# A convolution that leaves its tokens in raster order, token norms by bn_stats, and one pipeline stage less

**Trace summary.** The page is one execution under the profiler, slowest core; times in us unless marked ns, Lnnn a source line. Parts: engine busy times, 40 slices in busy tenths (PEclk is TensorE's granted clock), DMA queues, the critical chain, the costliest instruction groups (busy, mean ns, idle before and its releaser), DMA issues. The chain is left out here.

```text
span 1241.8 us, 18297 instructions
## 1 busy us (share of the span) xinstructions
PE 1188.2 (96%) x5774; PEld 931.4 (75%) x5774; DVE 1028.0 (83%) x2090; ACT 925.4 (75%) x1845; POOL 890.3 (72%) x807
## 2 busy tenths in 40 slices
PE   3799999999999999999999999999999999899996
PEld 3578788888878878888788888888887887566663
DVE  1688888888888888888888888888888888559995
ACT  1677878888787878788787878878787876537774
POOL 3377878777777777777787877777777777236773
PEclk7899999999999999999999999999999999859995
DMA  9124434444444534302444444444344440000111
GB/s 213 33 77 113 117 102 111 119 123 108 102 125 114 119 102 106 98 1 51 102 119 113 125 102 102 127 117 113 102 118 112 125 104 1 1 1 21 27 27 32
DMA packets 88556, 112.64 MB, mean 91 GB/s; under 512 B 25595, under 2 KB 75276, under 8 KB 88460
## 3 DMA queue, kind: packets, MB, share of 16 engines
q1 hardware_dynamic: 87196, 107.32, 34.2%
q0 software_dynamic: 1264, 4.15, 1.2%
HBM read 57.96 MB, written 53.48 MB: 90 GB/s over the span
## 5 line engine op out<-in xcount | busy, mean ns | idle before, releaser
L305 ACT ACTIVATE hidden<-hidden,shift,scale 128x256 f32<-128x256 f32 x864 | 430.7, 539 | 182.8 <-DVE shift L433 182.8
L487 POOL TENSOR_TENSOR scale<-power,half_power 128x6 f32<-128x6 f32 x144 | 190.8, 1325 | 181.9 <-DVE power L424 180.4
L439 DVE TENSOR_TENSOR g_l<-hidden,g_h 128x512 fp32r<-128x512 f32 x432 | 294.1, 681 | 2.9 <-ACT g_h L315 2.7
L418 DVE BATCH_NORM_STATS2 stats<-hidden 128x6 f32<-128x512 f32 x432 | 283.8, 684 | 0.2 <-PE hidden L565 0.2
L315 ACT CAST g_h<-hidden 128x512 fp32r<-128x512 f32 x432 | 253.5, 587 | 21.8 <-ACT hidden L305 0.4
L493 POOL TENSOR_TENSOR xb_hl<-xb,xb_hl 64x512 fp32r<-64x512 f32 x144 | 187.1, 1300 | 71.5 <-DVE shift L433 44.9
L498 POOL TENSOR_TENSOR xa_l<-xa,xa_h 128x512 fp32r<-128x512 f32 x144 | 188.8, 1311 | 11.3
L577 PE MATMUL switched<-g_h,w2a_h 128*128 128x512 f32 x432 | 173.1, 401 | 5.8 <-ACT g_h L315 3.6
L586 PE MATMUL switched<-g_l,w2b 128*128 128x512 f32 x432 | 172.5, 399 | 0.4
L578 PE MATMUL switched<-g_h,w2a_l 128*128 128x512 f32 x432 | 171.7, 398 | 0.0
L584 PE MATMUL switched<-g_h,w2b 128*128 128x512 f32 x432 | 171.5, 397 | 0.0
(11 more groups left out here) (133 smaller groups left out, 1916.2 us busy)
## 6 DMA issues: line engine op xcount, KB each, us to landing
swap<-new_a SPq DMA_DIRECT2D x64, 512.0 KB, 2.8
xa<-swap SPq DMA_DIRECT2D x128, 192.0 KB, 3.3
swap<-new_b SPq DMA_DIRECT2D x64, 256.0 KB, 3.5
xb<-swap SPq DMA_DIRECT2D x64, 192.0 KB, 4.0
xa<-swap SPq DMA_DIRECT2D x64, 128.0 KB, 3.5
xb<-swap SPq DMA_DIRECT2D x64, 64.0 KB, 3.7
tok<-in_x_dram SPq DMA_DIRECT2D x32, 96.0 KB, 3.4
out_dram<-o SPq DMA_DIRECT2D x32, 96.0 KB, 2.3
```

The lines of the kernel that those rows point to most:

```text
L305: nc.scalar.activation(hidden[:, k, t, :].rearrange("p (l b) -> p b l", b=2)[:, b], hidden[:, k, t, :].rearrange("p (l b) -> p b l", b=2)[ ...
L418: nc.vector.bn_stats(stats[:, k, t, :, :].rearrange("p b s -> p (b s)"), hidden[:, k, t, :]).then_inc(S["stat"], 1)
L439: nc.vector.tensor_tensor(g_l[:, k, t, :], hidden[:, k, t, :], g_h[:, k, t, :].bitcast(F32), ALU.subtract).then_inc(S["gl"], 1)
L487: nc.gpsimd.tensor_tensor(scale[:, st.slot(), :], power[:, st.slot(), :], half_power[:, :], ALU.pow).then_inc(S["rstd"], 1)
```

**Starting point.**

- median of 3 runs: 1242.45 us
- profiled execution, its own time: 1243.56 us
- span of its trace: 1241.8 us
- busy: TensorE, VectorE, ScalarE, GpSimd: 1188.2 (96%), 1028.0 (83%), 925.4 (75%), 890.3 us (72%)
- mean granted TensorE clock: 0.959
- token stage: from about 1075 us to the end

**Computes.**

```python
def _switch(x, W1, ln_b, W2, b2, rs):          # 4 tokens x 48 channels -> 384 -> 192
    B, L, U = x.shape
    h = x.reshape(B, L // 4, 4 * U)
    f = jnp.einsum('blu,uv->blv', h, W1)
    f = f - jnp.mean(f, axis=1, keepdims=True) + ln_b
    f = f * jax.lax.rsqrt(jnp.mean(f * f, axis=1, keepdims=True) + LN_EPS)
    g = jax.nn.gelu(f, approximate=True)
    s = jnp.einsum('blv,vu->blu', g, W2) + b2
    out = jax.nn.sigmoid(rs) * h + s * CAND_W
    return out.reshape(B, L, U)

seq = x.reshape(B, N, U)[:, flat]              # raster -> Z-order
for b in range(n_blocks):
    for _ in range(level_count):               # 4; then seq = seq[:, ror]
        ...
    for _ in range(level_count):               # 4; then seq = seq[:, rol]
        ...
    seq = _switch(seq, ...)
x = seq[:, inv].reshape(B, Wd, Ht, U)          # Z-order -> raster

def _ln_t(v, eps=1e-05):
    m = jnp.mean(v, axis=-1, keepdims=True)
    s = jnp.var(v, axis=-1, keepdims=True)
    return (v - m) / jnp.sqrt(s + eps)

t = _to_tokens(x)
t = t + _L1_attn_ref(_ln_t(t), ...)            # 6 heads of 8, (q k^T) v without softmax
t = t + _L1_ffn_ref(_ln_t(t), ...)             # q_mul = float8 e5m2, q_acc = float16:
                                               # y = q_acc(q_acc(W2 h) + b2), h = relu(q_acc(q_acc(W1 x) + b1))
```

**Patch.** In the last block the segment of three layers and the last layer become four segments of one layer. The last three of them have layouts (BY_ROWS) that place the columns with the row bits first, so that the transposes of the token stage find tokens in raster order; each copy into and out of such a layout is made in two parts. The permutation matrix, its matmul and the `digits` copy go. The token norms take mean and sum of squares from `bn_stats`, one instruction for two tokens per partition, instead of two reductions and a square on ScalarE. The bias and the relu of one half of the hidden units move from VectorE to ScalarE. NORM_1 joins the turn of the transposes (lags 0 to 4, 20 turns), and the transposes of the small weights partly move into the convolution's last step.

```diff
+BY_ROWS = {rows: f"row bits first, {rows} rows below the top digit" for rows in (2, 4, 8)}
...
-        for unit, layers, layout, way_out in (
-            (u, LEVELS, LOW_FIRST, ROR),
-            (u + 1, 1, LOW_FIRST, ROL),
-            (u + 1, LEVELS - 1, IN_ORDER, ROL),
-            (u + 2, 1, IN_ORDER, LAST if block == BLOCKS - 1 else STAY),
-        ):
+        parts = [(u, LEVELS, LOW_FIRST, ROR), (u + 1, 1, LOW_FIRST, ROL)]
+        if block < BLOCKS - 1:
+            parts += [(u + 1, LEVELS - 1, IN_ORDER, ROL), (u + 2, 1, IN_ORDER, STAY)]
+        else:
+            parts += [(u + 1, 1, IN_ORDER, ROL), (u + 1, 1, BY_ROWS[2], ROL), (u + 1, 1, BY_ROWS[4], ROL),
+                      (u + 2, 1, BY_ROWS[8], LAST)]
+        for unit, layers, layout, way_out in parts:
...
+def parts(layout):
+
+    return (0, 1) if layout in BY_ROWS.values() else (0,)
...
+def by_group(x, pair, group, layout, part=0):
 
     v = x[:, bass.ds(pair, 1), :].rearrange("p a (e g m) -> p (a e) g m", e=4, g=2)[:, :, group, :]
     if layout == LOW_FIRST:
         return v.rearrange("p e (m b) -> p m e b", b=2)
+    for rows, name in BY_ROWS.items():
+        if layout == name:
+            return v[:, 2 * part:2 * part + 2, :].rearrange("p c (n m) -> p n c m", n=rows)
...
+def like(tile, layout, part=0):
 
     if layout == LOW_FIRST:
         return tile.rearrange("p (m e b) -> p m e b", e=4, b=2)
+    for rows, name in BY_ROWS.items():
+        if layout == name:
+            return tile.rearrange("p (r n c m) -> p r n c m", r=2, n=rows, c=2)[:, part]
...
         def high_xa(st, ahead):
             k, layout = st.slot(ahead), st.seg(ahead).layout
-            nc.scalar.copy(like(xa_h[:, k, :], layout), by_group(xa, st.pair(ahead), k, layout)).then_inc(S["xh"], 1)
+            for i in parts(layout):
+                last = nc.scalar.copy(like(xa_h[:, k, :], layout, i), by_group(xa, st.pair(ahead), k, layout, i))
+            last.then_inc(S["xh"], 1)
...
-            nc.gpsimd.tensor_tensor(
-                like(xa_l[:, k, :], layout), by_group(xa, st.pair(ahead), k, layout),
-                like(xa_h[:, k, :].bitcast(F32), layout), ALU.subtract).then_inc(S["xla"], 1)
+            for i in parts(layout):
+                last = nc.gpsimd.tensor_tensor(
+                    like(xa_l[:, k, :], layout, i), by_group(xa, st.pair(ahead), k, layout, i),
+                    like(xa_h[:, k, :].bitcast(F32), layout, i), ALU.subtract)
+            last.then_inc(S["xla"], 1)
...
-            nc.gpsimd.tensor_scalar(like(kept[:, st.slot(), :], layout), by_group(x_, st.pair(), st.slot(), layout),
-                                    sig[:, u:u + 1], cb[:, u:u + 1], ALU.mult, ALU.add).then_inc(S["kept"], 1)
+            for i in parts(layout):
+                last = nc.gpsimd.tensor_scalar(like(kept[:, st.slot(), :], layout, i), by_group(x_, st.pair(), st.slot(), layout, i),
+                                               sig[:, u:u + 1], cb[:, u:u + 1], ALU.mult, ALU.add)
+            last.then_inc(S["kept"], 1)
...
-NORM_1, ATTEND, NORM_2, EXPAND, REDUCE = 1, 2, 3, 4, 5
+NORM_1, ATTEND, NORM_2, EXPAND, REDUCE = 0, 1, 2, 3, 4
...
         for t in turns():
+            if t.has(NORM_2):
+                inverse_root(t.i - NORM_2, t.slot(NORM_2), 1)
             if t.has(NORM_1):
                 inverse_root(t.i - NORM_1, t.slot(NORM_1), 0)
             if t.has(NORM_2):
                 s, k = t.i - NORM_2, t.slot(NORM_2)
-                inverse_root(s, k, 1)
-
+                pool.wait_ge(V["centred"][1], s + 1)
...
-        def square(s, k, which):
-            act.wait_ge(V["centred"][which], s + 1)
-            nc.scalar.activation(squares[:, k, which, :, :], centred[:, k, which, :, :], ACT.Square).then_inc(V["squares"][which], 1)
...
         def hidden(s, k, half):
 
+            cols = slice(half * 512, half * 512 + 512)
             for hh in range(2):
                 act.wait_ge(S["h_ps"], 4 * s + 2 * half + hh + 1)
-                nc.scalar.copy(h_16[:, k, hh, half * 512:half * 512 + 512], h_ps[0:HH, hh, :]).then_inc(S["h_16"], 1)
+                nc.scalar.copy(h_16[:, k, hh, cols], h_ps[0:HH, hh, :]).then_inc(S["h_16"], 1)
+            act.wait_ge(S["h_16"], 4 * s + 2 * half + 2)
+            if s >= 2:
+
+                act.wait_ge(S["h_q"], 2 * (s - 2) + half + 1)
+            nc.scalar.activation(h_b[:, k, 1, cols], h_16[:, k, 1, cols], ACT.Relu, bias=b1_q[:, 1:2]).then_inc(S["h_b1"], 1)
 
         for t in turns():
             if t.has(NORM_1):
 
-                act.wait_ge(S["raster"], t.i - NORM_1 + 1)
-                if t.i - NORM_1 >= KEPT:
-                    act.wait_ge(S["o"], t.i - NORM_1 - KEPT + 1)
-                nc.scalar.copy(normed(t.i - NORM_1), turned[:, 0:SPOTS * CH].rearrange("p (j c) -> p j c", c=CH)).then_inc(S["tok"], 1)
+                act.wait_ge(S["tz"], t.i + 1)
+                if t.i == 0:
+
+                    act.wait_ge(S["turned_w"], 1)
+                if t.i >= KEPT:
+                    act.wait_ge(S["o"], t.i - KEPT + 1)
+                nc.scalar.copy(normed(t.i), turned[:, 0:SPOTS * CH].rearrange("p (j c) -> p j c", c=CH)).then_inc(S["tok"], 1)
...
-            if t.has(0):
-
-                act.wait_ge(S["tz"], t.i + 1)
-                nc.scalar.copy(digits[:, t.slot(0), :], turned[:, 0:SPOTS * CH]).then_inc(S["digits"], 1)
...
     def vector(dve):
-        def sum_up(s, k, which):
-
-            nc.vector.tensor_reduce(total[:, k, which, :], normed(s), AX.X, ALU.add).then_inc(V["total"][which], 1)
+        def take_moments(s, k, which):
+
+            for j in range(0, SPOTS, 2):
+                nc.vector.bn_stats(moments[:, k, which, j:j + 2, :].rearrange("p e m -> p (e m)"),
+                                   normed(s)[:, j:j + 2, :].rearrange("p e c -> p c e")).then_inc(V["moments"][which], 1)
+
+        def variance(s, k, which):
+            dve.wait_ge(V["moments"][which], SPOTS // 2 * (s + 1))
+            nc.vector.tensor_scalar(spread[:, k, which, :], moments[:, k, which, :, 2], 1.0 / CH, LN_T_EPS, ALU.mult, ALU.add).then_inc(V["spread"][which], 1)
 
         def centre(s, k, which):
 
-            dve.wait_ge(V["total"][which], s + 1)
-            nc.vector.scalar_tensor_tensor(centred[:, k, which, :, :], total[:, k, which, :].unsqueeze(2).to_broadcast([P, SPOTS, CH]),
-                                           -1.0 / CH, normed(s), ALU.mult, ALU.add).then_inc(V["centred"][which], 1)
-
-        def variance(s, k, which):
-            dve.wait_ge(V["squares"][which], s + 1)
-            nc.vector.tensor_reduce(total[:, k, which, :], squares[:, k, which, :, :], AX.X, ALU.add).then_inc(V["sum_sq"][which], 1)
-            dve.wait_ge(V["sum_sq"][which], s + 1)
-            nc.vector.tensor_scalar(spread[:, k, which, :], total[:, k, which, :], 1.0 / CH, LN_T_EPS, ALU.mult, ALU.add).then_inc(V["spread"][which], 1)
+            nc.vector.tensor_tensor(centred[:, k, which, :, :], normed(s),
+                                    moments[:, k, which, :, 1].unsqueeze(2).to_broadcast([P, SPOTS, CH]), ALU.subtract).then_inc(V["centred"][which], 1)
 
         def add_bias(s, k, half):
             cols = slice(half * 512, half * 512 + 512)
-            dve.wait_ge(S["h_16"], 4 * s + 2 * half + 2)
-            for hh in range(2):
-
-                nc.vector.tensor_scalar(h_b[:, k, hh, cols], h_16[:, k, hh, cols], b1_q[:, hh:hh + 1], 0.0,
-                                        ALU.add, ALU.max).then_inc(S["h_b"], 1)
+            dve.wait_ge(S["h_16"], 4 * s + 2 * half + 1)
+            nc.vector.tensor_scalar(h_b[:, k, 0, cols], h_16[:, k, 0, cols], b1_q[:, 0:1], 0.0, ALU.add, ALU.max).then_inc(S["h_b0"], 1)
...
-            if t.has(NORM_1):
-                dve.wait_ge(S["tok"], t.i - NORM_1 + 1)
-                sum_up(t.i - NORM_1, t.slot(NORM_1), 0)
             if t.has(NORM_2):
-                dve.wait_ge(S["bias"], 4)
                 dve.wait_ge(S["t2"], t.i - NORM_2 + 1)
-                sum_up(t.i - NORM_2, t.slot(NORM_2), 1)
-            if t.has(NORM_1):
-                centre(t.i - NORM_1, t.slot(NORM_1), 0)
+                take_moments(t.i - NORM_2, t.slot(NORM_2), 1)
+                variance(t.i - NORM_2, t.slot(NORM_2), 1)
             if t.has(REDUCE):
                 quantise(t.i - REDUCE, t.slot(REDUCE), 1)
+            if t.has(NORM_1):
+                dve.wait_ge(S["tok"], t.i + 1)
+                take_moments(t.i, t.slot(0), 0)
+                variance(t.i, t.slot(0), 0)
             if t.has(NORM_2):
                 centre(t.i - NORM_2, t.slot(NORM_2), 1)
...
+            if t.has(NORM_1):
+                centre(t.i, t.slot(0), 0)
+            if t.i == 0:
                 biases()
-            if t.has(NORM_2):
-                variance(t.i - NORM_2, t.slot(NORM_2), 1)
...
+        for i in range(2):
+            done = nc.tensor.transpose(turned[0:HH, at_w2 + i * CH:at_w2 + (i + 1) * CH], w2_raw[:, i * HH:(i + 1) * HH], eye[0:CH, 0:CH])
```

(94 more changed lines are left out.)

39 lines of the change are left out of this document (13 added, 26 removed).

**Effect.** Slower: a run takes 3.0% more time than it did.

The changed kernel takes 1277.32 us, the median of 4 runs (1275.29 to 1280.18), against 1242.37 us for the kernel before (4 runs, 1237.5 to 1243.58). The ratio is 1.0301, with a 95% interval of 1.0268 to 1.0334. The profiled execution took 1275.29 us with a span of 1273.3 us, at a mean granted clock of 0.914 (before 0.959). The mean granted clock of all four executions lies between 0.914 and 0.916, so the profiled one is no exception.

What follows compares the result with a forecast made beforehand. VectorE was taken to set the pace in the full token stage, TensorE in the convolution and first half-clock turns. Gains of 8 + 5.5 + 2 less 1 make 14.5 us, giving 1228 us, between 1216 and 1245 us.

Steps and rivals of the forecast that it cites:

- The sum: Whole kernel: 8 + 5.5 + 2 - 1 = 14.5 us gained, giving 1228 us.
- a granted clock of 0.59: Token stage: one 4 us stretch with TensorE busy throughout, cited as showing that its clock is marginal.
- the rival: Token stage: TensorE's clock may fall to half and stay, ten turns about 11 us, end near 1260 us; any slower end 0.14.
- the forecast's other three terms: Outside VectorE's full turns: 5.5 us from half-clock turns, 2 us at the front, 1 us lost in convolution copies.
- VectorE: 0.8 us a turn: Full token-stage turns: fewer reductions and bias additions, less eight bn_stats, net about 0.8 us a turn, 8 us over some ten.
- The price of the new statistics: Token stage, VectorE: bn_stats over 96 elements estimated at 0.2 to 0.25 us each, 1.6 to 2.0 us per turn.
- Half-clock turns without the permutation: First token-stage turns: the 1.58 us permutation matmul of a 12.8 us turn goes; four such turns give 5 to 6 us.
- The front: Start of the token stage: the stage that falls out saves no whole turn, only 2 us, as attention awaits its normalisation.
- The tail: End of the kernel: changes by a microsecond at most.
- The convolution: ScalarE and GpSimd copies split in two in 24 of 144 steps; both engines have slack, so 1 us lost.

**Why the prediction was wrong.**

Predicted were 1228 us, within 1216 to 1245. The kernel takes 1277.32 us. The main cause is TensorE's clock: after the change it stays at its 1.2 GHz level from about 1078 to 1247 us, and a turn of the token stage takes 11.63 us, where the kernel before ran at 2.4 GHz from about 1115 to 1207 us with turns of 7.82 us. Ten such turns lose 35.4 us, and the span grew by 31.5. The clock stays down because the change both takes a matmul out of each turn and puts the transposes of the next sample at another place in it. That it is the clock, and no wait of the new order, is shown by matmul work that computes nothing: with 384 extra columns per turn the changed kernel took 1230.55 us, with turns of 7.49 us in the same order, and with them in the first four turns only, three of four executions took about 1225 us.

**The step that failed.** The sum took for granted that the clock would rise in the changed kernel when it does in the old one. It counted the permutation matmul's 1.58 us a turn as gain alone, at half clock, and gave no cost to what its loss and the new place of the transposes do to the clock. What the runs showed in its place is a clock of 0.50 through all full turns, 11.63 us each instead of the 7.0 us that the forecast comes to (7.82 less 0.8). The text named the other case, a clock that falls to half with ten turns of about 11 us and an end near 1260 us, and gave any slower end a chance of 0.14. The profile had signs for it: a granted clock of 0.59 in a stretch in which TensorE was busy throughout, and a clock that was at 0.50 from 1090 to 1114 us, through two turns, although TensorE had hardly an idle moment. Of the rival, the clock was right and its course was not. The clock did not fall in the running pipeline; it did not rise before the last gram had started. The rival's 1260 us came out too low for two reasons. It is 1228 us plus ten times 3.2 us, and so keeps VectorE's gain of 8 us in a case in which VectorE does not set the pace. And a turn takes 11.63 us at half clock, not 11. With both put right, 1242.45 - 6.5 + 10 x (11.63 - 7.82) gives an estimate of 1274 us, 6.5 us being the forecast's other three terms (5.5 + 2 - 1).

**What keeps the clock down.** Two parts of the change together: with either one undone, most of the loss is gone. One takes the permutation matmul away. With it cut from 384 to 48 columns in the old kernel, the time was 1244.74 us, against 1239.75 us for the old kernel on the same chip: the clock rose a turn later and dipped. The other moves each sample's transposes to the start of the turn, between the second product of the hidden units and the gram. With them and ScalarE's copy of their result put back and the matmul still missing, the changed kernel took 1243.6 us. With the work put back and the transposes at their new place it took 1230.55 or 1227.84 us, depending on where the work stood. So putting back the place is worth 34 us and the work 47 to 49 us, give or take 3 us, and they don't add up: the loss needs both.

The Trainium skill, on the page "TensorE: Matmul & The Clock Gate", section "Part 4: PE-mode transpose", says that transposes don't count as TensorE being busy in the way that matmuls do, and that the full clock doesn't engage for them. This case agrees in what raises the clock: with three of four transposes per sample left out, so with less TensorE work, the clock rose at 1150 us instead of 1247, and the one execution took 1244.95 us. In the changed kernel as well the rise came in the first turn that had no new sample to transpose. Once the clock is up, transposes run at it too: in the old kernel four of them take 1.11 us at half clock and 0.66 us at full.

**Open.** How matmuls have to lie in time for the clock to rise is not settled. An unbroken stretch of 7.5 us of matmuls was the idea behind moving the transposes back, and the extra work between gram and transposes helped without one. Chance plays a part too: the kernel with the extra work in four turns stayed at half clock in one of four executions. The transposes at their new place in the old kernel with its full permutation matmul were not tried, nor was ScalarE's copy moved by itself. Each course of the clock is that of one profiled execution; of the others only the time and the mean clock are known.

**VectorE: 0.8 us a turn, over ten turns 8 us.** The price of the new statistics was right: 241 ns for 96 elements, against 0.2 to 0.25 us estimated. (The six instructions that go add up to 2.86 us and not 2.8, which changes nothing.) But nothing of the gain shows at half clock, where VectorE waits 32 us in nine turns for TensorE. At full clock, with the extra matmul only in the first four turns, VectorE is busy for 6.87 us a turn (61.83 us in nine) instead of 7.69 (46.13 us in six), which is the forecast 0.8 us. That it fits is partly luck, for two changes that the sum did not have nearly cancel: the product with the inverse root took 1174 ns where it took 547, beside one of GpSimd's own, and the two casts to float8 took 817 ns where they took 1070. The turn takes 7.36 us and so gains only 0.46: the inverse root that VectorE needs is now the second of two on GpSimd, and VectorE waits 0.36 us a turn for it.

**Half-clock turns without the permutation: four at 1.58 us, 5 to 6 us in all.** Right for one turn, too large in all. From the third to the fourth gram it is 10.99 us after and 12.47 before, and from the second to the third 9.35 and 10.32. But from the first to the second it is 9.52 us after and 8.65 before, as the old kernel's clock was above half there (0.71 and 0.72 in the two stretches of 4 us from 1082 us) and the new one's at 0.50. With the 1.58 us ahead of the first gram, 3.2 us are gained.

**The front: 2 us.** The first gram starts 4.9 us earlier. 1.58 us of that are the permutation matmul, which stood right ahead of it, and 1.1 us come from the convolution itself, whose last shift was at 1062.43 instead of 1063.52 us. The other 2.2 us fit the term. Up to the fourth gram the gain is 6.5 us, as much as the three terms forecast together (5.5 + 2 - 1), but not by the same parts.

**The tail: a microsecond at most.** It is 3.1 us shorter, 27.82 us after the sixteenth gram instead of 30.96. The clock was at full there for a few microseconds (1.00 from 1250 to 1254 us), where the old kernel's stayed at 0.50; how much of the 3.1 us comes from that was not tried.

**The convolution: 1 us lost.** No loss is seen in the profiled execution. The split copies cost GpSimd 5.2 us a step instead of 4.1 (twice 746, 735, 562 and 555 ns for 256 elements, against 1306, 1291, 770 and 763 ns for 512), and TensorE still was busy for 30.00 of 30.00 us from 930 to 960 us.

**What to carry to other kernels.**

Where a stage runs partly at half clock, find out what raised the clock before you take matmul work out of it or move transposes. As here, a turn with less matmul work may not get the full clock, and then TensorE becomes the limit although it has less to do (11.63 us a turn instead of 7.82). Give that case a chance that matches how late and how unsteadily the clock rose before the change. A few matmuls of no use in the first turns are a cheap test of whether this is the matter, and here they made the kernel 1.1% faster than the old one in three of four executions. In every turn they were surer: the kernel stayed under 1238 us in all ten executions with them ahead of the sample's transposes (0.65% faster) and under 1234 us in all four with them ahead of those of the norm (1.1% faster).

**What the runs showed of the hardware.**

- TensorE can be busy without a break at 1.2 GHz for 140 us without rising to the full clock (20.00 us busy in each of the seven stretches of 20 us from 1100 to 1240 us). The Trainium skill, page "TensorE: Matmul & The Clock Gate", section "Part 1: The HAM clock gate", counts the warm-up as less than 1% of a typical kernel's span. Here ten turns at half clock, of 11.63 us instead of the 7.36 that the same order took at full clock, cost 43 us of 1273.3, that is 3.4%, so for this kernel the measurement decides.
- Once it was up, the clock stayed up in turns that had no more matmul work than those in which it would not rise: 73.61 us at 1.00 in ten turns without extra work. With the transposes at the old place, or with few of them, it fell again after its first rise (at about 1151 and 1177 us).
- Of two nearly equal elementwise products, VectorE's took 1174 ns while GpSimd's ran beside it, against 547 ns in the kernel before.
